# A two-layer gated cross-attention and expert kernel: the second normalised row moves from VectorE to ScalarE and GpSimd

## The diff under test

VectorE's `(x1 - mean) * rstd` goes. GpSimd makes `shift = mean * rstd * -1` (128x1) after its rstd, and ScalarE makes xn2 as `Identity(rstd * x1 + shift)`, in its program between the first group of exponentials and the last high part of the probabilities. GpSimd's scatter gets a wait for xn2. TensorE's wait for xn2 is as before, now ended by ScalarE.

```diff
--- before.py
+++ after.py
@@ -145,7 +145,7 @@
         vz_even, vz_odd = sem("vz_even"), sem("vz_odd")
         x_ld, xr_ld, x1_st = ([sem(f"{n}{k}") for k in range(2)] for n in ("x_loaded", "xr_loaded", "x1_stored"))
         st1, ag1, ve1, rs1, xn1_d = (sem(f"ln1_{n}") for n in ("stats", "aggr", "var", "rstd", "done"))
-        st2, ag2, ve2, rs2, xn2_d = (sem(f"ln2_{n}") for n in ("stats", "aggr", "var", "rstd", "done"))
+        st2, ag2, ve2, rs2, sh2, xn2_d = (sem(f"ln2_{n}") for n in ("stats", "aggr", "var", "rstd", "shift", "done"))
         t1, xhi_d, xlo_d = sem("x_turned"), sem("x_hi"), sem("x_lo")
         sc_mm, nm_d, ex_d, rc_d, nrm_d = (sem(n) for n in ("scores", "negmax", "exped", "recip", "probs"))
         pt_d, phi_d, plo_d, pv_d = sem("probs_turned"), sem("probs_hi"), sem("probs_lo"), sem("attn_out")
@@ -216,6 +216,7 @@
         mv = sb("mv", [P, 2, 2, 2], F32, attn)
         vre = sb("vre", [P, 2, 2], F32, attn)
         rstd = sb("rstd", [P, 2, 2], F32, attn)
+        shift = sb("shift", [P, 2], F32, attn)
         nmx = sb("nmx", [P, 2, H], F32, attn)
         esum = sb("esum", [P, 2, H], F32, attn)
         rinv = sb("rinv", [P, 2, H], F32, attn)
@@ -796,9 +797,14 @@
                         wait(act, sc_mm, t.done(T0 * 3, 3, less=6))
                         f(xTh[:, t.slot(2), :], XB[:, 0:D], ACT.Copy).then_inc(xhi_d, 1)
                     exps(0)
+                    t = s.at(-3)
+                    if t.exists(NT):
+                        act.wait_ge(sh2, t.done(T0))
+                        wait(act, scat[t.slot(4)], t.at(-4).dmas(4, l * NT // 4, 2))
+                        f(xn2[:, t.slot(4), 0:D], x1[:, t.slot(2), :], ACT.Identity, scale=rstd[:, 1, t.slot(2):t.slot(2) + 1],
+                          bias=shift[:, t.slot(2):t.slot(2) + 1]).then_inc(xn2_d, 1)
                     if s.at(-2).exists(NT):
                         probs_high(2)
-                    t = s.at(-3)
                     if t.exists(NT):
                         act.wait_ge(t2, t.done(T0))
                         wait(act, lg_d, t.done(T0, less=1))
@@ -1020,11 +1026,6 @@
                         v.tensor_scalar(ex2[:, qb, 2:3], ex2[:, qb, 1:2], 1.0, None, ALU.add).then_inc(rb_d, 1)
                     if r.exists(NT):
                         normalize(0)
-                    if in_y:
-                        dve.wait_ge(rs2, t.done(T0))
-                        wait(dve, scat[t.slot(4)], t.at(-4).dmas(4, l * NT // 4, 2))
-                        v.tensor_scalar(xn2[:, t.slot(4), 0:D], x1[:, t.slot(2), :], mv[:, 1, t.slot(2), 0:1],
-                                        rstd[:, 1, t.slot(2):t.slot(2) + 1], ALU.subtract, ALU.mult).then_inc(xn2_d, 1)
                     if in_b:
                         after_b(2)
                         v.scalar_tensor_tensor(out=slot[:, tb.slot(4), :], in0=meta_b[:, M_E:M_E + TOPK], scalar=float(CAP),
@@ -1333,6 +1334,10 @@
                         pool.wait_ge(ve2, t.done(T0))
                         q = slice(t.slot(2), t.slot(2) + 1)
                         g.tensor_tensor(rstd[:, 1, q], vre[:, 1, q], neghalf[:], ALU.pow).then_inc(rs2, 1)
+                        pool.wait_ge(rs2, t.done(T0))
+                        wait(pool, xn2_d, t.done(T0, less=2))
+                        g.tensor_scalar(shift[:, q], mv[:, 1, t.slot(2), 0:1], rstd[:, 1, q], -1.0,
+                                        ALU.mult, ALU.mult).then_inc(sh2, 1)
                     t = s.at(-2)
                     if t.exists(NT):
                         pool.wait_ge(xr_ld[t.slot(2)], t.dmas(2, R0))
@@ -1348,6 +1353,7 @@
                     t = s.at(-5)
                     if t.exists(NT):
                         gate(pool, "pool", rb_d, t.done(RB0[l], RB[l]))
+                        pool.wait_ge(xn2_d, t.done(T0))
                         for k in range(TOPK):
                             g.indirect_dma_start(
                                 out=xg, out_offset=bass.IndirectOffsetOnAxis(ap=slot[:, t.slot(4), k:k + 1], axis=0),
```

## The computation

```python
x = x + tanh(g_xattn[0]) * xattn0(layernorm(x), ctx)   # 16 heads of 64, 77 keys, 4 x 1024 rows of 256
x = x + tanh(g_ffn[0])   * moe0(layernorm(x))          # sigmoid gate, top 2 of 8 experts, relu squared
x = x + tanh(g_xattn[1]) * xattn1(layernorm(x), ctx)
x = x + tanh(g_ffn[1])   * moe1(layernorm(x))          # softmax over the top 2, gelu
# layernorm(x) = (x - mean) / sqrt(var + 1e-5), over the 256 columns
```

## Where the time went without the edit

| what | value |
|---|---|
| measured time | 1443.46 us median of 3 (1441.16 to 1443.55) |
| the profiled execution's own time | 1441.84 us |
| its span | 1440.0 us |
| PE (TensorE) busy | 1316.5 us, 91% |
| DVE (VectorE) busy | 1091.5 us, 76% |
| ACT (ScalarE) busy | 817.4 us, 57% |
| POOL (GpSimd) busy | 779.1 us, 54% |
| mean granted TensorE clock | 0.955 of full speed |

### One profiled run, no edit

The page is one execution under the profiler, slowest core; times in us unless marked ns, Lnnn a source line. Parts: engine busy times, 40 slices in busy tenths (PEclk is TensorE's granted clock), DMA queues, the critical chain, the costliest instruction groups (busy, mean ns, idle before and its releaser), DMA issues.

```text
span 1440.0 us, 35206 instructions
## 1 busy us (share of the span) xinstructions
PE 1316.5 (91%) x8422; PEld 1144.4 (79%) x8423; DVE 1091.5 (76%) x4421; ACT 817.4 (57%) x3092; POOL 779.1 (54%) x719
## 2 busy tenths in 40 slices
PE   7999999999868999999978899999998489999994
PEld 3678999999763788888868798888887469988883
DVE  0468999999993577766647699999999867677663
ACT  0338777777751466655534677777787334444441
POOL 1311344444552488888875124443445638888887
PEclk9999999999985899999999999999999789999998
DMA  5201222223443277777771012212244347777776
GB/s 148 66 6 37 68 75 76 75 68 123 144 143 110 47 110 107 108 107 105 107 133 19 22 50 75 75 58 74 75 148 133 118 72 108 106 110 107 106 105 73
DMA packets 119358, 129.51 MB, mean 90 GB/s; under 512 B 14033, under 2 KB 110289, under 8 KB 119249
## 3 DMA queue, kind: packets, MB, share of 16 engines
q0 software_dynamic: 47040, 54.55, 25.8%
q1 hardware_dynamic: 72208, 73.68, 16.7%
HBM read 61.00 MB, written 67.17 MB: 89 GB/s over the span
## 4 chain that ended last, share of the span: by engine, by line
PE 27%; DVE 27%; issue 18%; POOL 16%; DMA 9%; ACT 2%; POOLq 1%; SPq 0%; DVEq 0%; ACTq 0%
POOL x_between L1374 7%; POOL out L1374 7%; DVE EX L974 6%; DMA out<-yt,spot 4%; DVE nmx L930 3%; DMA x_between<-yt,spot 3%; PE SC L503 3%; DVE PTl L920 3%; PE SC L543 2%; PE YB L551 2%; PE SC L551 2%; PE SC L552 2%; PE SC L553 2%; DVE xn L1026 2%; PE YB L553 2%
## 5 line engine op out<-in xcount | busy, mean ns | idle before, releaser
L784 ACT ACTIVATE EX<-SC,nmx 128x77 f32<-128x77 f32 x1024 | 319.4, 346 | 51.7 <-DVE nmx L930 51.6
L1374 POOL DMA_INDIRECT out<-yt,spot x142 | 220.4, 1552 | 64.0 <-issue 37.6
L1374 POOL DMA_INDIRECT x_between<-yt,spot x142 | 221.1, 1557 | 48.7 <-issue 38.7
L784 ACT ACTIVATION_READ_ACCUMULATOR EX<-SC,nmx 128x1 f32 x1024 | 233.2, 228 | 0.0
L551 PE MATMUL YB<-VW,PTh 128*128 128x256 f32 x640 | 202.2, 316 | 4.0 <-DVE PTl L920 2.1
L1344 POOL TENSOR_TENSOR rstd<-vre,neghalf 128x1 f32<-128x1 f32 x64 | 35.1, 549 | 289.2 <-DVE vre L1074 289.2
L552 PE MATMUL YB<-VW,PTh 128*128 128x256 f32 x640 | 186.1, 291 | 0.0
L553 PE MATMUL YB<-VW,PTl 128*128 128x256 f32 x640 | 186.0, 291 | 0.0
L1352 POOL DMA_INDIRECT expert_rows_in<-xn,slot x128 | 139.7, 1091 | 65.5 <-DVE xn L1084 36.5
L1237 DVE SCALAR_TENSOR_TENSOR spot<-far,tok,spare 128x1 uint32<-128x1 f32 x284 | 60.1, 218 | 122.8 <-DMA x_between<-yt,spot 63.9
L772 ACT ACTIVATE PTh<-PT 128x512 fp32r<-128x512 f32 (+1 forms) x192 | 102.8, 545 | 87.5 <-PE PT L567 87.5
(11 more groups left out here) (220 smaller groups left out, 3799.7 us busy)
## 6 DMA issues: line engine op xcount, KB each, us to landing
xgt<-expert_rows_in SPq DMA_DIRECT2D x142, 132.0 KB
Wraw<-in_up SPq DMA_DIRECT2D x16, 512.0 KB, 4.6
Wraw<-in_dn SPq DMA_DIRECT2D x16, 512.0 KB, 5.6
xin<-in_x SPq DMA_DIRECT2D x32, 128.0 KB, 2.1
xr<-in_x SPq DMA_DIRECT2D x32, 128.0 KB, 2.5
x_between<-x SPq DMA_DIRECT2D x32, 128.0 KB, 2.4
xin<-x_between SPq DMA_DIRECT2D x32, 128.0 KB, 2.0
xr<-x_between SPq DMA_DIRECT2D x32, 128.0 KB, 2.5
```

The lines of the kernel that those rows point to most:

```text
L784: m = f(EX[:, q, h * NKEY:(h + 1) * NKEY], SC[g][:, k:k + NKEY], ACT.Exp, bias=nmx[:, q, h:h + 1], accum_out=esum[:, q, h:h + 1])
L1374: g.indirect_dma_start(out=x, out_offset=bass.IndirectOffsetOnAxis(ap=spot[:, k, t.slot(4), :], axis=0), in_=yt[:, t.slot(4), :], in_offse ...
```

## Timing with the edit

New time over old: 1.0157, so slower.

The changed kernel takes 1467.95 us, median of 4 runs (1462.86 to 1468.78), against 1443.51 us (1441.16 to 1445.47, 4 runs) for the kernel before. The ratio is 1.0157, 95% interval 1.0138 to 1.0176: slower by about 24 us. The profiled execution took 1468.78 us; its span is 1467.0 us.

The account below looks back on a forecast made before the run. The prediction took TensorE to pace the attention step: 0.75 us of new stall less about 0.3 recovered, 0.45 us a step, over 64 steps with milder layer ends about +26 us, so 1468 us, from 1450 to 1486.

Parts of the forecast that it names:

- The path: Attention step: TensorE's path gets xn2 at about 308.6 to 308.75, some 0.8 us later than TensorE began the turn.
- GpSimd's shift cost nothing: GpSimd after rstd: one more 128x1 operation should end before 308.2 and cost nothing.
- The sum: Attention steps: 0.75 us new stall less about 0.3 recovered, 0.45 us a step; over 64 steps about +26 us.
- new stall: TensorE's turn of xn2, waiting for ScalarE behind six exponentials: 0.75 us a step.
- about 0.3 us recovered: TensorE's waits for VectorE at last probabilities and xn2: at most 0.46 us a step back, probably about 0.3.
- milder: Ends of each layer: effect milder than in other steps, allowed for in the about +26 us; no separate size.
- A term that was mis-sized: ScalarE's xn2 pass over 128x256, after the first six exponentials: about 0.43 us.
- the same picture: Layer 1's step: TensorE turns at 1004.43, exponentials end near 1004.7, xn2 would come near 1005.1.
- The other side: Attention: VectorE sets the period, exponentials begin earlier; about 0.2 us a step saved, 1431 us; chance of faster 0.12.

## Looking back

### Why the prediction was right, and where it missed

The main cause: ScalarE makes xn2 behind six exponentials, so TensorE's turn of xn2 waits for it in nearly every step. TensorE's matmul wait there grew from 23.3 us (20 times) to 59.1 us (60 times). With the same work moved ahead of those exponentials, and nothing else changed, the wait was 8.4 us and the kernel took 1423.69 us, 44.3 us less than the changed kernel's 1467.95 us and 18.5 us less than the kernel before, measured beside it.

- **The path held.** The prediction said that TensorE paces the attention step and that xn2 would now come some 0.8 us later than TensorE had begun its turn. In the steps shown the matmuls stood idle for 0.96 us in layer 0 and 0.95 us in layer 1. TensorE ran no later product in that gap, though in the layer 0 step the first products with the values had had their inputs since 306.05 and the turn began at 307.20. The Trainium skill, page "TensorE: Matmul & The Clock Gate", section "Step-by-step: what each phase is for", says that matmuls stay in program order and only weight loads are pulled ahead. The trace agrees for the matmuls: the first product began at 307.39, behind the turn.
- **The work itself is not the cost.** With the ScalarE pass and the GpSimd shift added beside the old xn2, the kernel took 1439.18 us, ratio 0.9981 (0.9963 to 1.0000). ScalarE had room: in the kernel before it waited 51.6 us in all for VectorE's maxima, in the changed kernel 7.1 us. The prediction let GpSimd's shift cost nothing. In the changed kernel ScalarE waited for it only at the ends of the layers, 14.9 us in five waits.
- **The sum, met in part by luck.** The prediction took 0.75 us of new stall and about 0.3 us recovered in each of 64 steps, 48 less 19 us. As totals these look well sized: the two kernels that differ in the place alone are 44.3 us apart (42.9 us with each set against its own runs of the kernel before), and the kernel with xn2 early is 18.5 us below the kernel before. By step they were not. In the first 25 steps of each layer the late place cost 1.05 us a step in layer 0 and 0.78 us in layer 1, and the kernel with xn2 early gained only 0.18 and 0.25 us. So the changed kernel lost 0.87 and 0.53 us a step where 0.45 us was forecast, 35.0 us in these 50 steps. Its last six steps of each layer, which the prediction only called milder, gave 10.5 us back. Two errors of opposite sign brought the forecast of 1468 us to the 1467.95 us measured.
- **What stays open at the ends of the layers.** The mean granted clock in those last six steps was 0.88 in the kernel before, and 0.95 and 0.92 in the changed one. The kernel with the work added beside the old xn2, in which VectorE keeps its load, also took 5.9 us less there than the kernel before, at 0.92. How much of the gain is VectorE's relief and how much the clock was not separated.
- **A term that was mis-sized.** ScalarE's pass was priced by its copy of a 128x256 tile out of a bank, 0.43 us. It was recorded at 0.60 to 0.64 us. In the layer 0 step 0.69 us passed from its start to that of the turn. The Trainium skill, page "ScalarE: Activation LUTs", section "What ACT_TABLE_LOAD costs", gives 186 ns + 0.833 ns an element with immediate scale and bias and about 93 ns more for each per-partition operand. By that page an estimate for two such operands and 256 elements is 585 ns; the recorded 599 to 642 ns are 2 to 10% above it.
- **A step that failed.** The prediction gave both layers the same picture. The idle time in the step was alike, but layer 0's attention grew by 17.1 us and layer 1's by 7.4 us. Before the change layer 1 took 312.6 us from its first to its last x1, layer 0 302.9 us; after it both took 320.0 us. With xn2 early they took 293.6 (layer 0) and 300.8 us (layer 1): so in layer 1 the relief was larger (11.7 against 9.3 us) and the lateness cheaper (19.2 against 26.4 us). With xn2 late the first 25 steps averaged 10.2 us in both layers, where the kernel before took 9.3 us in layer 0 and 9.7 us in layer 1: the late turn sets one pace for both, and layer 1 had less to lose. Why layer 1's step was longer before was not tested.
- **The other side.** The strongest rival of the prediction was that VectorE sets the period and gives most of its 0.83 us back. That 0.83 us was one step's: over all 64 the median of VectorE's xn2 was 0.405 us, and VectorE's busy time fell by 32.0 us, 0.50 us a step. Some relief is real, but the late turn buries it: in the changed kernel VectorE waits 57.2 us for the product with the values, in the kernel before 6.3 us.

### What to carry to other kernels

When an operation moves to another engine, its place in the new engine's program decides more than its length there: find the consumer's start in the trace, and put the operation before it, not behind whatever the engine does next. Here one place cost 24 us and the place six exponentials earlier gained 18.5 us, with the same instructions. A less busy engine by its share of the span isn't a free one at the moment that counts. And a forecast made by step is checked by step: here the total agreed while both its terms were off.

### What the runs showed of the hardware that was not expected

- GpSimd's shift, a 128x1 multiply by two scalars, averaged 265 ns in layer 0's attention (180 to 380 us of the changed kernel), its 128x1 power for this rstd 567 ns in the same steps (GpSimd's spans in the profile are rough): one small GpSimd operation is not like another.
- In layer 0, 180 to 380 us, GpSimd's addition to the residual row averaged 1010 ns in the kernel before and 781 ns in the changed one, with the same operands. In the kernel before it stood in the same part of the step as VectorE's xn2, but that alone doesn't explain it: with xn2 early on ScalarE it averaged 967 ns, and with VectorE's xn2 moved later 734 ns. What it does hang on was not tested.
